# An attention stage with its norms on ScalarE and four row buffers, and scatters with semaphores of their own

## The edit

The attention stage is written anew. Pool only scatters. The reciprocal deviation of both norms is computed on ScalarE as exp(-0.5 ln(variance + eps)), the shift on VectorE. TensorE sums both score terms and adds the mask, as a bfloat16 tile through the identity, in one accumulation, and ScalarE copies the sum out. A column of ones in `h` gives the softmax's sum with the mixing product. The ELU takes fewer operations, the routing's operations on both choices are merged, the rank products are five instead of fourteen, and the two weights of each token are computed once for all groups at the end. The second norm is written straight into the first row buffer; there are four row buffers. All groups' inputs are loaded ahead into buffers of their own. Each scatter signals one of four semaphores of its buffer, here, in the second routing and in the experts; whoever waits for a group's scatters waits for all four. The table of expert tiles drains VectorE between its operations where it waited on a semaphore before.

Of the bodies of VectorE and ScalarE only the new lines and the context are shown; so, too, of the loads.

```diff
+        c.landed = [[ctx.enter_context(nc.semaphore(f"landed{b}_{q}")) for q in range(SPREAD)] for b in range(TURN)]
+        c.landed_before = [[0] * SPREAD for b in range(TURN)]
...
+def wait_landed(eng, c, b, groups):
+    for one, before in zip(c.landed[b], c.landed_before[b]):
+        eng.wait_ge(one, groups * (16 * TOPK * G // SPREAD) + before)
+def groups_landed(c, buffers):
+    for b in range(buffers):
+        c.landed_before[b] = [n + NG // buffers * (16 * TOPK * G // SPREAD) for n in c.landed_before[b]]
...
-    for k, t in [divmod(m, G) for m in range(first, last)]:
+    for m in range(first, last):
+        k, t = divmod(m, G)
         pool.indirect_dma_start(
             out=queue, out_offset=bass.IndirectOffsetOnAxis(ap=r.slots[at.b][:, k, t:t + 1], axis=0),
-            in_=r.rows[k][at.b][:, t, :], in_offset=None).then_inc(r.queued[at.b], 16)
+            in_=r.rows[k][at.b][:, t, :], in_offset=None).then_inc(c.landed[at.b][m % SPREAD], 16)
...
-        instruction.then_inc(b.step, 1)
-        v.wait_ge(b.step, count_of[0])
+        v.drain()
...
+def staged(eng, body):
+    def step(i, j):
+        groups = [Group(i, j - lag) for lag in range(5)]
+        if type(i) is int:
+            groups = [g if 0 <= g.s < NG else None for g in groups]
+        body(*groups)
+    for j in range(TURN):
+        step(0, j)
+    with eng.Fori(1, NG // TURN) as i:
+        for j in range(TURN):
+            step(i, j)
+    for j in range(4):
+        step(NG // TURN, j)
...
+            def load(s):
+                sp.dma_start(c.x[:, s * G:(s + 1) * G, :],
+                             x[s * GN:(s + 1) * GN, :].rearrange("(t p) d -> p t d", p=P)).then_inc(arrived[s], 16)
+                sp.dma_start(adj_sb[:, s * G:(s + 1) * G, :],
+                             adj[s * GN:(s + 1) * GN, :].rearrange("(t p) d -> p t d", p=P)).then_inc(arrived[s], 16)
+            def pass_on(s):
+                sp.wait_ge(arrived[s], 32)
+                sp.nop(nofuse=True).then_inc(here, 1)
+            load(0)
+            for dst, src in ((wT_sb[:], gat_wT), (a2_sb[:], gat_a2), (w_sb[:], gat_w), (gw_sb[:], gate_w),
                              (gb_sb[:], gate_b.partition_broadcast(P))):
                 sp.dma_start(dst, src).then_inc(loaded, 16)
+            load(1)
+            for s in range(2, NG):
+                load(s)
+                pass_on(s - 2)
             for dst, src in small_weights:
                 sp.dma_start(dst, src).then_inc(small_loaded, 16)
+            for dst, src in weights:
+                sp.dma_start(dst[:], src).then_inc(next_loaded, 16)
+            pass_on(NG - 2)
+            pass_on(NG - 1)
...
             make_constants(pool, c)
-
             def body(g0, g1, g2, g3, g4):
                 if g4:
-                    queue_rows(pool, c, r, VK, AR1, c.queue0, g4, 0, 3)
-                if g0:
-                    rstd_and_shift(pool, c, norm1, VN1, GN1, AN1, g0)
-                if g4:
-                    queue_rows(pool, c, r, VK, AR1, c.queue0, g4, 3, 5)
-                if g2:
-                    rstd_and_shift(pool, c, norm2, VN2, GN2, AN2, g2)
-                if g4:
-                    queue_rows(pool, c, r, VK, AR1, c.queue0, g4, 5, 8)
-
-            five_deep(pool, body)
+                    wait(pool, VK, "slots", g4.s)
+                    wait(pool, AC, "rows", g4.s)
+                    alone(pool, c)
+                    for k in range(TOPK):
+                        for t in range(G):
+                            pool.indirect_dma_start(
+                                out=c.queue0,
+                                out_offset=bass.IndirectOffsetOnAxis(ap=slots[g4.b][:, k, t:t + 1], axis=0),
+                                in_=rows[g4.b][:, k, t, :], in_offset=None).then_inc(c.landed[g4.b][t % SPREAD], 16)
+            staged(pool, body)
...
+            v.memset(eps[:], EPS)
+            for b in range(2):
+                v.memset(h[b][:, :, D:D + 1], 1.0)
+            v.memset(both[:], 0.0)
+            v.memset(pbd[:], 0.0).then_inc(fixed, 1)
...
             def body(g0, g1, g2, g3, g4):
                 if g2:
                     wait(v, QA, "mixed", g2.s)
+                    v.reciprocal(halves(rinv[:].unsqueeze(2)), half_o[:, :, :, D:D + 1]).then_inc(VU.sem, 1)
+                if g0:
+                    v.wait_ge(here, g0.s + 1)
+                    alone(v, c)
+                    stats(norm1, VN1, g0.s)
+                if g2:
+                    wait(v, VU, "rinv", g2.s)
+                    wait(v, AZ, "elu", g2.back(1))
+                    v.tensor_tensor(halves(z[:]), half_o[:, :, :, 0:D], halves(bc(rinv[:], D)),
                                     ALU.mult).then_inc(VU.sem, 1)
                 if g1:
+                    wait(v, AE, "e", g1.s)
                     v.scalar_tensor_tensor(out=e[:], in0=e[:], scalar=0.2, in1=e[:], op0=ALU.mult,
                                            op1=ALU.max).then_inc(VA.sem, 1)
+                if g0:
+                    aggregate(norm1, VN1, g0.s)
                 if g1:
                     wait(v, VA, "lrelu", g1.s)
                     v.tensor_reduce(rowmax[:], e[:], AX.X, ALU.max).then_inc(VA.sem, 1)
                 if g0:
+                    if type(g0.s) is int and g0.s == 0:
+                        copy_products()
+                    if type(g0.s) is not int or g0.s >= 2:
+                        wait(v, QX, "s", g0.back(2))
+                    v.tensor_scalar(neg[g0.b % 2][:], adj_sb[:, bass.ds(g0.s * G, G), :], 0.0, NEG, ALU.is_le, ALU.mult).then_inc(VM.sem, 1)
                 if g1:
                     wait(v, VA, "max", g1.s)
                     v.tensor_tensor(e[:], e[:], bc(rowmax[:], N), ALU.subtract).then_inc(VA.sem, 1)
+                if g0:
+                    shift(norm1, VN1, AN1, g0.s)
                 if g3:
+                    wait(v, QR, "scored", g3.s)
+                    v.tensor_tensor(score[:], scores_ps.rearrange("p (t e) -> p t e", t=G),
+                                    gb_sb[:, None, :].to_broadcast([P, G, E0]), ALU.add).then_inc(VS.sem, 1)
+                    v.tensor_copy(rows[g3.b][:, :, :, D:ROW].bitcast(I32),
+                                  c.ids[:, :, bass.ds(g3.s * G, G)].unsqueeze(3)).then_inc(VS.sem, 1)
+                if g2:
+                    wait(v, VU, "z", g2.s)
+                    xs = c.x[:, bass.ds(g2.s * G, G), :]
+                    v.scalar_tensor_tensor(out=xz[:], in0=z[:], scalar=-1.0, in1=xs,
+                                           op0=ALU.max, op1=ALU.add).then_inc(VU.sem, 1)
+                if g3:
+                    wait(v, VS, "scores", g3.s)
+                    alone(v, c)
+                    for t in range(G):
+                        last = v.max(top[:, t, :], score[:, t, :])
                     last.then_inc(VS.sem, 1)
+                if g2:
+                    wait(v, VU, "xz", g2.s)
+                    wait(v, AZ, "elu", g2.s)
+                    v.scalar_tensor_tensor(out=xs, in0=elu[:], scalar=1.0, in1=xz[:],
+                                           op0=ALU.min, op1=ALU.add).then_inc(VU.sem, 1)
                 if g3:
+                    wait(v, VS, "top", g3.s)
+                    alone(v, c)
+                    for t in range(G):
+                        last = v.max_index(where[:, t, :], top[:, t, :], score[:, t, :])
+                    last.then_inc(VS.sem, 1)
+                if g2:
+                    wait(v, VU, "x1", g2.s)
+                    alone(v, c)
+                    stats(norm2, VN2, g2.s)
+                if g3:
+                    wait(v, VS, "where", g3.s)
+                    v.tensor_tensor(hot[:], c.iota_e[:, None, None, 0:E0].to_broadcast([P, TOPK, G, E0]),
+                                    bc(where[:, :, 0:TOPK].rearrange("p t k -> p k t"), E0),
+                                    ALU.is_equal).then_inc(VS.sem, 1)
+                if g2:
+                    aggregate(norm2, VN2, g2.s)
+                if g3:
+                    v.tensor_tensor(gap[:, bass.ds(g3.s * G, G)], top[:, :, 1], top[:, :, 0], ALU.subtract)
+                    wait(v, VS, "hot", g3.s)
+                    v.tensor_tensor(both[:, 0:G, :], hot[:, 0, :, :], hot[:, 1, :, :], ALU.add).then_inc(VS.sem, 1)
+                if g2:
+                    shift(norm2, VN2, AN2, g2.s)
+                if g3:
+                    carry = c.carry[:, 0:E0]
+                    wait(v, QK, "ranked", g3.s)
+                    wait(v, VK, "carried", g3.back(1))
+                    v.tensor_tensor(rank[:], ranks_ps[:, 0:G * E0].rearrange("p (t e) -> p t e", t=G),
+                                    carry[:, None, :].to_broadcast([P, G, E0]), ALU.add).then_inc(VK.sem, 1)
+                    wait(v, VK, "ranked", g3.s)
+                    v.tensor_tensor(carry, ranks_ps[:, G * E0:(G + 1) * E0], carry, ALU.add).then_inc(VK.sem, 1)
```

(169 more changed lines are left out.)

237 lines of the change are left out of this document (73 added, 164 removed).

## What the kernel has to compute

```python
def _L0_gnn_ref(input, adj, W, a):
    h = jnp.matmul(input, W)
    s1 = jnp.einsum('bnf,f->bn', h, a1)
    s2 = jnp.einsum('bnf,f->bn', h, a2)
    e = jax.nn.leaky_relu(s1[:, :, None] + s2[:, None, :], negative_slope=0.2)
    e = jnp.where(adj > 0, e, NEG_BIG)
    return jax.nn.elu(jnp.matmul(jax.nn.softmax(e, axis=2), h))
...
x = x + _L0_gnn_ref(_layernorm(x, axis=-1), adj, L0_gnn_W, L0_gnn_a)
x = x + _L0_ffn_ref(_layernorm(x, axis=-1), ...)     # 8 experts, hidden 512, relu, two best per token
x = x + _L1_gnn_ref(_layernorm(x, axis=-1), adj, ...) # three GRU layers
x = x + _L1_ffn_ref(_layernorm(x, axis=-1), ...)     # 16 experts, hidden 256, gated, two best per token
```

## The kernel as it stood

| | before |
|---|---|
| time, median of 3 runs | 1259.27 us (1259.14 to 1262.27) |
| the profiled execution | 1260.22 us, its span 1258.4 us |
| TensorE busy | 987.8 us (78%) |
| VectorE busy | 816.6 us (65%) |
| Pool busy | 630.1 us (50%) |
| ScalarE busy | 578.6 us (46%) |
| granted TensorE clock, mean | 0.867 |

### One profiled run, no edit

One profiled execution on the slowest core, in us unless ns is written; L12 is line 12 of the kernel. 1 busy time (PEld: TensorE's weight loads), 2 busy tenths in 40 slices (PEclk: granted clock), 3 DMA queues, 4 the chain that ended last, 5 costly groups with the idle time before them and its releaser, 6 DMA issues. The chain is left out here.

```text
span 1258.4 us, 28510 instructions
## 1 busy us (share of the span) xinstructions
PE 987.8 (78%) x6752; PEld 804.2 (64%) x6753; DVE 816.6 (65%) x3187; ACT 578.6 (46%) x1436; POOL 630.1 (50%) x686
## 2 busy tenths in 40 slices
PE   3766655359999999749999998999972399999930
PEld 2555544259999999725555555555442399999930
DVE  5787787536666666437788787788764255555527
ACT  3656555224443443225556555565541144444425
POOL 3477777725555555500152542633626266766630
PEclk9666666569999999969999999999995699999975
DMA  4223231222222222130130330331103533333239
GB/s 111 77 82 101 78 107 41 70 62 73 70 69 69 71 69 67 39 109 11 58 92 10 100 90 11 100 96 46 34 15 64 79 93 90 92 90 94 78 106 324
DMA packets 126206, 98.74 MB, mean 78 GB/s; under 512 B 33864, under 2 KB 115400, under 8 KB 126152
## 3 DMA queue, kind: packets, MB, share of 16 engines
q1 hardware_dynamic: 105536, 61.24, 18.3%
q0 software_dynamic: 17152, 35.29, 8.8%
q10 hardware_dynamic: 3464, 1.59, 0.7%
HBM read 55.44 MB, written 42.62 MB: 78 GB/s over the span
## 5 line engine op out<-in xcount | busy, mean ns | idle before, releaser
L1435 POOL DMA_INDIRECT result<-e_y,e_ids x280 | 281.8, 1006 | 219.5 <-DVE e_y L1550 105.3
L1464 PE MATMUL e_ps_h<-e_xT,e_up_of 128*128 128x128 f32 x2240 | 276.8, 277 | 0.0
L1464 PEld LDWEIGHTS e_ps_h<-e_xT,e_up_of 128*128 128x128 f32 x2240 | 265.1, 194 | 0.0
L1479 PE MATMUL e_ps_y<-w_sb,e_hT 128*128 x1664 | 208.4, 275 | 0.0
L1479 PEld LDWEIGHTS e_ps_y<-w_sb,e_hT 128*128 128x128 f32 x1664 | 196.9, 192 | 0.2 <-issue 0.2
L375 POOL DMA_INDIRECT queue<-g_q_rows,g_q_slots x128 | 130.6, 1021 | 80.5 <-DVE g_q_gap L320 42.7
L375 POOL DMA_INDIRECT queue<-a_r_rows,a_r_slots x128 | 129.7, 1014 | 52.1 <-issue 45.6
L1503 ACT ACTIVATE e_hT<-e_ps_h,b_sb 128x128 f32<-128x128 f32 x272 | 77.9, 368 | 113.0 <-PE e_ps_h L1464 112.9
L1532 DVE COPY e_up_of<-w_sb 128x512 f32 x280 | 116.0, 454 | 3.5 <-issue 0.8
L1558 DVE TENSOR_TENSOR e_hT<-e_ps_h,e_gate 128x512 f32<-128x512 f32 x72 | 49.8, 691 | 84.3 <-ACT e_gate L1512 84.2
L235 POOL TENSOR_TENSOR g_head_rstd<-g_head_vare,half_neg 128x4 f32<-128x4 f32 x16 | 16.3, 1020 | 174.1 <-DVE g_head_vare L228 174.1
(11 more groups left out here) (218 smaller groups left out, 1865.0 us busy)
## 6 DMA issues: line engine op xcount, KB each, us to landing
e_xq<-queue SPq DMA_DIRECT2D x280, 64.5 KB
g_y<-result SPq DMA_DIRECT2D x16, 512.0 KB, 4.4
o_y<-result SPq DMA_DIRECT2D x16, 512.0 KB, 5.3
w_sb<-w SPq DMA_DIRECT2D x48, 128.0 KB
result<-e_y,e_ids POOLq DMA_INDIRECT x280, 2.3
x_res<-x SPq DMA_DIRECT2D x16, 256.0 KB, 3.1
w_sb<-w SPq DMA_DIRECT2D x16, 256.0 KB
out<-x_res SPq DMA_DIRECT2D x16, 256.0 KB, 4.5
```

The source lines that it names most:

```text
L1435: pool.indirect_dma_start(out=result, out_offset=bass.IndirectOffsetOnAxis(ap=ids[at_down.k][:, t, :].bitcast(U32), axis=0), in_=y[at_down ...
L1464: last = pe.matmul(ps_h[b][:, t, q * P:(q + 1) * P], up_of[at_up.k % 4][:, t, q * P:(q + 1) * P], xT[at_up.k % 4][:, t, :], start=True, st ...
L1479: last = pe.matmul(ps_y[b][:, t * D:(t + 1) * D], hT[at_down.k % 4][:, t, q * P:(q + 1) * P], down[:, bass.ds(e * (chunks * P) + q * P, P) ...
```

## Expected

Pool was taken to bound the attention stage, at 13.9 us a step. First scatter at 46 us, 15 steps of 11.6 us (last ones nearer 10.4) and a final 10.4 us end near 228 us, 31 us earlier: 1228 us, between 1207 and 1249.

## On the chip

Run time went down by 2.9%.

| | before | after |
|---|---|---|
| median | 1260.02 us (1259.0 to 1266.07, 8 runs) | 1224.99 us (1221.7 to 1227.47, 8 runs) |
| ratio to before, 95% interval | | 0.9714 (0.9695 to 0.9734) |
| span of the profiled execution | 1258.4 us | 1223.7 us |
| first and last scatter of the attention stage begin | 47.95, 258.46 us | 48.74, 224.59 us |
| first load of the first experts | 262.25 us | 229.78 us |

The kernel is faster by 35.0 us, and nearly all of it was gained by the last scatter of the attention stage, which begins 33.9 us sooner. The experts start 32.5 us sooner, and the combination 34.4 us. These lines of Pool's timeline after answer to the earlier trace rows; the columns are the same.

The account below looks back on a forecast made before the run.

Parts of the forecast that it names:

- The step, predicted at 11.6 us: Attention stage: one step per group was to take 11.6 us, against 13.9 us in the kernel before.
- the next bound: Attention stage: order within a step, where ScalarE, TensorE and VectorE hand work over, was to bound it, not the scatters.
- the scatters' own pace: Attention stage: 10.4 us of scatters per group left on Pool; the last steps were to come nearer to this.
- The other way that the prediction weighed: Attention stage: norm-sum hand-overs and late rank products make a step of 14.5 us, time about 1280 us; no chance given.
- an old step before the scatters, of 12.7 us: Kernel before, 35.78 to 48.48 us: a step with Pool's norm operations inside it, put at 11.6 us in the new kernel.
- VectorE's estimate: Attention stage: VectorE's work per group was to fall from 11.1 us to 9.5 us through removed and merged operations.
- ScalarE's 9 us: Attention stage: with the powers and score copy added, one row copy given up, ScalarE was to need about 9 us.
- The first scatter was put at about 46 us: Attention stage: scatters were to begin at about 46 us, against 47.95 us in the kernel before.
- a forecast of 228: Attention stage: the scatters of all 16 groups were to end near 228 us, about 31 us earlier than before.
- The experts were rightly expected to gain or lose little: Experts, second routing and combination: to move by little, a few more semaphore waits off their longest path.
- the wait of the row copies for the scatters: Attention stage: four row buffers were to remove this wait; no size given.

## Afterwards

### Why the prediction was right

**The main cause.** In the old attention stage Pool set the pace: besides eight scatters of 1.27 us it computed both norms' deviations and shifts, and its step was 13.9 us, without a wait for another engine. The change took those operations away. With them put back and all else left new the kernel took 1260.8 us, as much as before (ratio 1.0015); with them taken away and all else left old it took 1243.5 us against 1258.4 us (ratio 0.9877). So Pool's relief is needed for the gain and is worth 15 us alone. The run with the norms put back is not Pool's own work throughout: in four of eleven steps Pool also stood for VectorE's variance, 7.0 us in all, and only the other seven, of 13.5 to 13.8 us, show Pool alone at the old pace.

**Where the other 20 us came from.** Once Pool only scattered, with all else old, it waited 3 us a step for VectorE's routing; the step was 12.9 us, and VectorE was the busiest engine. The new stage has fewer VectorE operations. With four of the removed ones added again, 1.9 us a step, the new kernel took 1241.3 us, 16.3 us more, and its step was 12.97 us. So VectorE's work bears on the new step, and these four operations are worth about 16 us there. That taking them out of the old order gained as much is argued from this and was not run; the parts of the masks on TensorE, the sums by a column of ones and the merged routing were not separated. The gains do not add up in either order, since the shorter work gained nothing while Pool computed the norms.

**That Pool, and not VectorE, bounded the old step, although VectorE was busy longer.** From 126 to 190 us VectorE was busy 51.1 us and Pool 49.3. But between two scatters lie 0.30 us of issue that do not count as busy, and Pool's timeline had no wait for another engine. The Trainium skill, in "Perfetto Trace Analysis", section "Identifying the Most-Contended Engine", says to find the bottleneck of Vector, Scalar and GPSIMD by occupancy and to optimise the highest first. This case's runs differ: that rule names VectorE by 51.1 to 49.3, and the new stage with the norms left on Pool gained nothing, although VectorE was then busy only 33.8 of 64 us.

**The step, predicted at 11.6 us.** Ten steps took 11.39 us each. The reason given was that hand-overs between the engines, and not the scatters, would be the next bound. It held for these steps, in which Pool waited 1 us a step for slots; the last four groups went at the scatters' own pace of 10.2 us, as the prediction said they nearly would. The other way that the prediction weighed, hand-overs that make a step of 14.5 us, did not come: the longest step with scatters took 12.14 us. But the size of 11.6 us was in part luck. It was set from an old step before the scatters, of 12.7 us, from which the norm operations on Pool were to go. The same step of the new kernel took 12.97 us, so that step was not shortened at all. VectorE's estimate was too high, 9.5 us per step against 8.0; ScalarE's 9 us was near (47.85 / 64 x 11.39 = 8.5). The one hand-over that looked longest, ScalarE's copy of the turned rows, was not shown to be the bound by itself: moved to the front it gave 1220.0 us, 5 us less, with 95% intervals that just overlap, and its wait mostly reappeared at others.

**The start and the end.** The first scatter was put at about 46 us and began at 48.74, no sooner than before (47.95). The two steps ahead of it began at 24.23 us against 23.89 and took 23.8 us together against 24.6; why the second of them was no shorter was not found. The last scatter ended at 225.5 us against a forecast of 228. Two misses cancelled in part: the start was 2.7 us later than forecast, and the 16 groups took 176.8 us from there instead of 182. The experts were rightly expected to gain or lose little: their start moved by 32.5 us and the end of the span by 34.7.

**Row buffers.** The prediction counted the wait of the row copies for the scatters among what the change removes. Letting the rows wait for the scatters of the group three before, not four, took 1222.7 us against 1225.0, so the fourth buffer had no measurable part in the gain. From 64 to 210 us the wait itself, 10.0 us in nine steps before, was also gone in the old kernel with the norms taken off Pool, which keeps two buffers: it needed no more of them to go. Fewer than four buffers in the new stage were not tried.

**Semaphores.** With one semaphore for all scatters of a buffer, and one for both of an expert pair, the kernel took 1223.0 us, the same within its spread. The Trainium skill, in "DMA: Bandwidth & Descriptors", section "Why a DMA increments its semaphore by 16 and not by 1", says that a wait on a semaphore which two transfers in flight share can pass before the first has landed whole, and asks for one per slot in flight. That is a reason of correctness; no run here shows an early pass, and the two times show no cost of the separate ones beyond the spread.

**The logarithm and the exponential.** Moving the power to ScalarE costs two operations per norm, of 0.3 and 0.2 us, and no reload of function tables. The kernel after asks for a set with both functions at its start; the trace after has three table loads of 1283 ns, as many as before, and none within the steps. The Trainium skill agrees, in "ScalarE: Activation LUTs", section "Rules for kernel authors": exponential and logarithm share a set.

### What to carry to other kernels

An engine that issues scatters can be full before its busy time says so: look at its timeline for a step without a wait, and count the gaps of issue. Take small computations off such an engine first, if another has room for them (two pairs of them made 3.2 us of a 13.9 us step here), and then shorten the work of the others, which here gained nothing until then. A step read from the filling of a pipeline is compared only with the same step of the other kernel. Where two reasons must both hold, undo one in the new kernel and do the same one alone in the old: here 0 and 15 of 35 us.

### What the runs showed that was not expected

The step of the new stage goes with TensorE's granted clock, that of the old one did not. These are the windows of four neighbouring steps after, and of two before (the column behind the busy times is the granted clock):

```profile
116.92:127.51 10.59, 7.43 (x64) 6.72 (x62) 7.71 (x49) 8.41 (x22) 7.87 (x8) 0.84 0.14 44
127.51:138.87 11.36, 8.31 (x59) 7.37 (x58) 7.40 (x47) 8.43 (x21) 7.87 (x8) 0.70 0.16 52
138.87:151.01 12.14, 10.01 (x72) 8.86 (x69) 8.37 (x51) 8.93 (x22) 8.02 (x9) 0.72 0.13 44
151.01:161.75 10.74, 7.50 (x64) 6.79 (x62) 7.80 (x49) 8.56 (x22) 8.08 (x9) 0.84 0.14 43
```

```profile
107.08:120.95 13.87, 8.53 (x54) 7.13 (x54) 10.97 (x64) 8.16 (x19) 10.76 (x13) 0.62 0.29 85
120.95:134.80 13.85, 8.44 (x54) 7.04 (x54) 10.78 (x64) 8.10 (x19) 10.74 (x12) 0.62 0.29 86
```

The values lie between TensorE's two levels, 1.2 GHz (0.50) and 2.4 GHz (1.00), so the level changed within each step. Over all ten steps after, those at 0.84 took 10.6 to 10.8 us, and those at 0.70 to 0.72 took 11.3 to 12.1 us; they repeat in threes. Before, nine steps from 79 to 204 us had 0.62 and took 13.75 to 13.95 us, and the two ahead of them, at 0.75 and 0.71, took 13.65 and 13.82 us: there the clock made next to no difference. Beside one another on one chip, four runs of the new kernel with shared semaphores took 1214.6 to 1229.6 us and 13 runs of the kernel before 1256.4 to 1261.2 us (elsewhere one of its runs took 1266.1 us). That the clock makes this spread was only read from these windows and is not shown: no run changed the clock alone, and a step may have a higher clock because it is shorter. Nor need all of the spread lie in these steps. From the first load of the experts to the end, the profiled executions took 993.9 us after, 997.8 us with shared semaphores and 990.2 us with the rows three groups behind.
